# Three engines reordered in a fused attention kernel: row maxima, rotary products and residual sums

### Which function is being tuned?

```python
x = layernorm(x + attention1(x))        # one head of width 128, rotary, softmax over keys <= query + 1
for l in range(2):                      # DEPTH
    qkv = shift_token(x) @ wqkv[l]      # 8 heads of 64
    q, k = l2norm(q) * q_scale[l], l2norm(k) * k_scale[l]
    q, k = rotary_xpos(q, k)            # q * cos + rotate_half(q) * sin, both scaled by position
    x = x + local_attention(q, k, v) @ wo[l]      # windows of 64, each sees itself and the one before
    h = layernorm(shift_token(x)) * ln_g[l] + ln_b[l]
    a, g = split(h @ w1[l] + b1[l])
    x = x + (a * gelu(g)) @ w2[l] + b2[l]
return layernorm(x0 + x)                # x0 is the input of the two layers
```

### What does the change do?

Row maxima of the first attention: from tile 4 on, the banks ahead of the masked one are reduced by themselves behind a semaphore of their own, and the two results are joined in the operation that makes the bias. GpSimd splits the weights after tile 9 of the first attention instead of between the low parts of its operands. Local attention: VectorE makes the output copy right after the masking and then both sine halves; GpSimd makes the cosine product as keys and then queries, from tile 3 on after both sine halves instead of one; TensorE waits for the half that it needs. Second feed-forward: three residual sums stand ahead of hn_low(1) and the fourth ahead of the low parts of the first group; in both layers ScalarE makes hn_high(1) before the last two inverse roots. In the diff below declarations and the changed count of SyncE's wait are left out.

```diff
@@ -388,12 +390,11 @@
                     part = slice(GROUP * j, GROUP * (j + 1))
                     pool.wait_ge(s_qkh, 2 * j + s + 1)
                     g.tensor_tensor(lo[:, part], roped[:, s, :], hi[:, part].bitcast(F), ALU.subtract).then_inc(s_qkl, 1)
-            for j in range(2):
+            for j in range(GROUPS):
                 qk_low(j)
+            pool.wait_ge(s_o1, 10)
             split_wqkv(0)
-            qk_low(2)
             split_w12(0)
-            qk_low(3)
 
             def scale_cos(l, c):
                 rows = slice(CHUNK * c, CHUNK * (c + 1))
@@ -435,14 +436,16 @@
 
                 def front(t, T, u):
                     pool.wait_ge(s_scaled, 3 * (TILES // CHUNK * l + t // CHUNK + 1))
-                    if t >= 2:
-                        pool.wait_ge(s_ts, 2 * T + 1)
+                    if t >= 3:
+                        pool.wait_ge(s_ts, 2 * T + 2)
                     pool.wait_ge(s_qs, T + 1)
                     pool.wait_ge(s_ks, T + 1)
                     after(pool, s_tt, 2 * (T - 1))
-                    g.tensor_tensor(tc[u].rearrange("p (s h) d -> p s h d", s=2), qk_all[:, t].rearrange("p (s h) d -> p s h d", s=2),
-                                    scaled[:, 0, :, t:t + 1, :].to_broadcast([P, 2, HEADS, DH]),
-                                    ALU.mult).then_inc(s_tc, 1)
+                    for s in (1, 0):
+                        heads = slice(HEADS * s, HEADS * (s + 1))
+                        g.tensor_tensor(tc[u][:, heads, :], qk_all[:, t, heads, :],
+                                        scaled[:, 0, s, t:t + 1, :].to_broadcast([P, HEADS, DH]),
+                                        ALU.mult).then_inc(s_tc, 1)
                 for t in range(2):
                     stage(t, t % 2)
                 for t in range(TILES):
@@ -500,14 +503,15 @@
                     pool.wait_ge(s_fl, 2)
                     g.tensor_tensor(fin[64:128, a:N], x0[64:128, a + 1:N + 1], xb[64:128, a + 1:N + 1], ALU.add).then_inc(s_fl, 1)
                     pool.wait_ge(s_fl, 3)
+                if l == DEPTH - 1:
+                    pool.wait_ge(s_nlo, GROUPS * l + 1)
+                    for j in range(GROUPS - 1):
+                        residual_sum(j)
                 hn_low(1)
                 if l == DEPTH - 1:
-                    for j in range(GROUPS - 1):
-                        residual_sum(j)
+                    residual_sum(GROUPS - 1)
                 for j in range(GROUPS):
                     gated_low(GROUPS * l + j)
-                    if l == DEPTH - 1 and j == 0:
-                        residual_sum(GROUPS - 1)
                     if j + 2 < GROUPS:
                         hn_low(j + 2)
 
@@ -563,8 +567,10 @@
                     m += m % 2
                     q, k = (qt_hi[:, P * i:P * (i + 1)], qt_lo[:, P * i:P * (i + 1)]), (kt_hi[:, c:c + m], kt_lo[:, c:c + m])
                     for n_part, (a, b) in enumerate(((0, 0), (0, 1), (1, 0))):
-                        mm(ps[:, c // 512, 0:m], q[a], k[b], start=n_part == 0,
-                           stop=n_part == 2 and c // 512 not in masked, skip_group_check=True)
+                        ins = mm(ps[:, c // 512, 0:m], q[a], k[b], start=n_part == 0,
+                                 stop=n_part == 2 and c // 512 not in masked, skip_group_check=True)
+                    if c // 512 == masked[0] - 1:
+                        ins.then_inc(s_sf1, 1)
                 m = min(n - d, 512 - d % 512)
                 ins = mm(ps[:, d // 512, d % 512:d % 512 + m], ident_bf[:], mask1[:, 0:m], start=False, stop=True, skip_group_check=True)
                 if n - d > m:
@@ -664,7 +670,7 @@
 
                 def transposes(t, T, u, s, bank):
                     pe.wait_ge(s_ts, 2 * T + 2)
-                    pe.wait_ge(s_tc, T + 1)
+                    pe.wait_ge(s_tc, 2 * T + (1 if s else 2))
                     if s:
                         after(pe, s_xb, 2 * (T - 3))
                     else:
@@ -1006,13 +1012,14 @@
                 variance_log(2)
                 variance_log(3)
                 variance_log(4)
+                hn_high(1)
                 nc.scalar.preload_act_table(ACT.Exp)
                 inverse_root(2)
                 inverse_root(3)
                 nc.scalar.preload_act_table(ACT.Gelu)
                 for j in range(GROUPS):
                     J = GROUPS * l + j
-                    if j + 1 < GROUPS:
+                    if 0 < j < GROUPS - 1:
                         hn_high(j + 1)
                     gelu(J, 0)
                     gelu(J, 1)
@@ -1066,12 +1073,21 @@
                 v.tensor_tensor(roped[:, s, :], rope_tmp[:, 0, :], rope_tmp[:, 1, :], ALU.add).then_inc(s_qkt, 1)
 
             def maximum1(i):
+                scores = ps[:, 0:4, :].rearrange("p b n -> p (b n)")
+                col = slice(i % 2, i % 2 + 1)
+                unmasked = 512 * (i // 4)
+                after(dve, s_e1, i - 1)
+                if unmasked:
+                    dve.wait_ge(s_sf1, i - 3)
+                    v.tensor_reduce(nmax_full[:, col], scores[:, 0:unmasked], AX.X, ALU.max, negate=True).then_inc(s_mf1, 1)
                 dve.wait_ge(s_s1, i + 1)
-                after(dve, s_e1, i - 1)
-                v.tensor_reduce(nmax[:, i % 2:i % 2 + 1], ps[:, 0:4, :].rearrange("p b n -> p (b n)")[:, 0:keys1(i)],
-                                AX.X, ALU.max, negate=True).then_inc(s_m1, 1)
+                v.tensor_reduce(nmax[:, col], scores[:, unmasked:keys1(i)], AX.X, ALU.max, negate=True).then_inc(s_m1, 1)
                 dve.wait_ge(s_m1, i + 1)
-                v.tensor_scalar(bias[:, i % 2:i % 2 + 1], nmax[:, i % 2:i % 2 + 1], SCALE1, None, ALU.mult).then_inc(s_b1, 1)
+                if unmasked:
+                    dve.wait_ge(s_mf1, i - 3)
+                    v.tensor_scalar(bias[:, col], nmax[:, col], nmax_full[:, col], SCALE1, ALU.min, ALU.mult).then_inc(s_b1, 1)
+                else:
+                    v.tensor_scalar(bias[:, col], nmax[:, col], SCALE1, None, ALU.mult).then_inc(s_b1, 1)
 
             def residual1(i):
                 v.reciprocal(rinv[:, i % 2:i % 2 + 1], rsum[:, i % 2:i % 2 + 1]).then_inc(s_ri1, 1)
@@ -1262,16 +1278,15 @@
                         save_centred(2)
                     if t < TILES:
                         maximum(t, T, u)
-                    if t + 2 < TILES:
-                        times_sin(t + 2, T + 2, u, 0)
                     if t >= 2:
                         save_out(t - 2, T - 2, u)
                     if t == TILES:
                         save_centred(0)
+                    if t + 2 < TILES:
+                        times_sin(t + 2, T + 2, u, 0)
+                        times_sin(t + 2, T + 2, u, 1)
                     if t >= 2:
                         residual(t - 2, T - 2)
-                    if t + 2 < TILES:
-                        times_sin(t + 2, T + 2, u, 1)
                     if t < TILES:
                         invert_sums(t, T, u)
                 each_tile(0, TILES + 2, step)
```

More of the change, by code:

```diff
@@ L92, in build @@
         nmax = sb("nmax", [P, 2])
+        nmax_full = sb("nmax_full", [P, 2])
         bias = sb("bias", [P, 2])
@@ L151, in build @@
         s_s1, s_m1, s_b1, s_e1 = sem("scores1"), sem("max1"), sem("bias1"), sem("exp1")
+        s_sf1, s_mf1 = sem("scores1_unmasked"), sem("max1_unmasked")
         s_t1, s_pv1, s_ri1, s_o1 = sem("p1_transposed"), sem("out1"), sem("rinv1"), sem("res1")
@@ L308, in _ @@
                 if l + 1 < DEPTH:
-                    sp.wait_ge(s_tc, TILES * (l + 1))
+                    sp.wait_ge(s_tc, 2 * TILES * (l + 1))
                     sp.wait_ge(s_ts, 2 * TILES * (l + 1))
```

### What does the profiler show before the change?

One profiled execution on the slowest core, in us unless ns is written; L12 is line 12 of the kernel. 1 busy time (PEld: TensorE's weight loads), 2 busy tenths in 40 slices (PEclk: granted clock), 3 DMA queues, 4 the chain that ended last, 5 costly groups with the idle time before them and its releaser, 6 DMA issues.

```text
span 518.3 us, 12230 instructions
## 1 busy us (share of the span) xinstructions
PE 452.4 (87%) x4284; PEld 362.2 (70%) x4284; DVE 351.6 (68%) x1117; ACT 357.1 (69%) x1000; POOL 264.0 (51%) x247
## 2 busy tenths in 40 slices
PE   6777889997998699999988899995899999997692
PEld 3456778886776588888875676775788888864471
DVE  2676554557799767777765566997677777646356
ACT  2433443342898788888886967997888888869555
POOL 7653340001235376666634376981766666541961
PEclk9989999998899999999999899998999999998997
DMA  7424400000232522222247001333122222310002
GB/s 250 146 67 81 84 1 0 1 2 0 81 123 101 154 74 84 89 87 82 86 116 130 0 1 41 122 123 111 44 83 83 84 84 83 86 41 0 0 1 82
DMA packets 42184, 37.70 MB, mean 73 GB/s; under 512 B 21986, under 2 KB 28428, under 8 KB 42124
## 3 DMA queue, kind: packets, MB, share of 16 engines
q1 hardware_dynamic: 42124, 36.92, 24.4%
HBM read 27.47 MB, written 9.44 MB: 71 GB/s over the span
## 4 chain that ended last, share of the span: by engine, by line
PE 37%; DVE 33%; ACT 10%; issue 6%; POOL 4%; DVEq 0%; ACTq 0%; POOLq 0%
DVE big L1233 8%; PE ps L698 6%; PE ps L730 5%; PE ps L566 4%; DVE ss L1188 3%; DVE qk_all L1176 3%; DVE ss L1182 3%; PE ps L709 3%; DVE nmax L1071 3%; DVE ot L1245 3%; PE ps L586 2%; ACT big L928 2%; DVE big L1210 2%; PE ps L579 2%; PE ps L786 2%
## 5 line engine op out<-in xcount | busy, mean ns | idle before, releaser
L928 ACT ACTIVATE big<-big,smax 128x128 f32<-128x128 f32 x256 | 99.3, 390 | 19.9 <-DVE smax L1233 19.9
L443 POOL TENSOR_TENSOR big<-qk_all,scaled 128x1024 f32<-128x1024 f32 x32 | 77.1, 2408 | 52.9 <-DVE big L1210 34.0
L466 POOL TENSOR_TENSOR big<-big,sinv 128x1024 f32<-128x1024 f32 x32 | 60.7, 1897 | 37.8 <-DVE sinv L1239 37.7
L675 PE MATMUL ps<-ident,big 128*128 128x128 f32 x256 | 64.9, 293 | 8.0 <-DVE big L1210 2.5
L1233 DVE CUSTOM_DVE_ANT_0 big<-ps,mask,qinv 128x128 f32<-128x128 f32 x240 | 67.6, 347 | 4.1 <-PE ps L698 1.1
L675 PEld LDWEIGHTS ps<-ident,big 128*128 128x128 f32 x256 | 37.2, 145 | 16.5 <-issue 10.0
L928 ACT ACTIVATION_READ_ACCUMULATOR big<-big,smax 128x1 f32 x256 | 48.3, 189 | 0.0
L430 POOL CAST hs_hi<-x 128x128 fp32r<-128x128 f32 x16 | 4.7, 292 | 75.4 <-DVE x L1114 55.1
L586 PE MATMUL ps<-qk_all,big 128*128 128x128 f32 x272 | 37.7, 283 | 5.6 <-ACT big L864 2.8
L870 ACT ACTIVATE big<-ps,bias 128x129 f32<-128x129 f32 (+15 forms) x16 | 18.7, 1169 | 34.4 <-DVE bias L1074 34.4
L709 PE MATMUL ps<-ident,big 128*128 128x128 f32 x256 | 38.9, 274 | 3.5 <-POOL big L466 1.8
(11 more groups left out here) (166 smaller groups left out, 1248.6 us busy)
## 6 DMA issues: line engine op xcount, KB each, us to landing
v_dram<-v_tmp SPq DMA_DIRECT2D x32, 256.0 KB, 2.0
vs<-v_dram SPq DMA_DIRECT2D x32, 256.0 KB, 2.8
vm<-v_dram SPq DMA_DIRECT2D x62, 128.0 KB, 3.1
scaled<-in_xpos SPq DMA_DIRECT2D x8, 512.0 KB, 6.1
qk_all<-in_rope SPq DMA_DIRECT2D x4, 512.0 KB, 8.3
wqkv<-in_w_qkv SPq DMA_DIRECT2D x2, 768.0 KB, 4.5
big<-in_x SPq DMA_DIRECT2D x4, 256.0 KB, 7.1
out<-qk_all SPq DMA_DIRECT2D x4, 256.0 KB, 2.3
```

Source lines behind the costliest of these rows:

```text
L443: g.tensor_tensor(tc[u].rearrange("p (s h) d -> p s h d", s=2), qk_all[:, t].rearrange("p (s h) d -> p s h d", s=2), scaled[:, 0, :, t:t + ...
L466: g.tensor_tensor(pr.rearrange("p (b k) -> p b k", b=8), sc[u].rearrange("p (b k) -> p b k", b=8), sinv[:, :, None].to_broadcast([P, 8, P] ...
L675: mm(ps[:, bank, P * g:P * (g + 1)], cos[:, c:c + P], ident[:], is_transpose=True, start=True, stop=False)
L928: act_fn(sc[u][:, P * c:P * (c + 1)], sc[u][:, P * c:P * (c + 1)], ACT.Exp, scale=-1.0, bias=smax[:, u, c:c + 1], accum_out=ssum[:, c:c + ...
```

### How long did it take before?

| what | value |
|---|---|
| time, median of 3 runs | 519.38 us (519.23 to 521.17) |
| the profiled execution: its time, and its span | 520.14 us, 518.3 us |
| busy PE, DVE, ACT, POOL | 87%, 68%, 69%, 51% |
| chain that ended last, by engine | PE 37%, DVE 33%, ACT 10%, POOL 4% |
| local attention, scores of one tile to scores of the next | 6.36 us (220.47 to 226.83) |
| one step of it on the chain: sine half L1210, copy L1245, projection L730 | 0.60, 0.61, 1.13 us |
| scaling of the probabilities on POOL, L466 | 1897 ns each, 221.67 to 223.57; TensorE reads them at 224.56 |
| first layer, cosine of tile 2 on POOL, L443 | starts at 175.65, the first sine half at 174.82 |
| first attention, 12 score matmuls (four banks) on the chain | 2.43 us |
| v_tmp sum L1066 while POOL splits weights (at 26.03), and alone | 2.38, 0.69 us |

### What happened to the run time?

The kernel now needs 2.6% less time.

| kernel | median us (range) | ratio to the kernel before, 95% interval |
|---|---|---|
| before | 519.4 (519.23 to 521.17) | |
| with the change | 506.52 (505.46 to 507.58) | 0.9744 (0.9715 to 0.9774) |

12.9 us less; the profiled span went from 518.3 to 503.6 us. Later runs are told by their ratio to the kernel before, timed on the same chip: it took 520.59 us beside four of them, and 521.10 us beside the runs of the halves alone and of the cosine in one operation.

The account below looks back on a forecast made before the run. TensorE, almost never idle in local attention, was taken to bound its gain by its idle time. Terms of 5, 2, 3.5, 1.5, 5 and 0.5 us sum to 17.5 us; less 2 us for contention: 504 us, between 499 and 510.

Parts of the forecast that it names:

- The step of local attention: Local attention, output copy ahead of the sine halves: gain bounded by TensorE's idle time before the output projection, 5 us.
- The start of each layer: Local attention, tile 2: no wait for a sine, keys transposed after half a cosine; about 1 us a layer, 2 us.
- First attention: Row maxima from tile 4: whole banks reduced while the last is computed; about 0.3 us on 12 tiles, 3.5 us.
- Weight splits: Splits leave the projection phase, where one v_tmp sum took 2.38 us against 0.69: 1.5 us less.
- Second feed-forward: Residual sums of 3.82 us fit GpSimd's gap, so the second hn_lo comes near 485 us: 5 us less.
- the first feed-forward: The feed-forward part of the change was also to gain 0.5 us in the first feed-forward.
- Contention: VectorE and GpSimd slowing each other: 2 us given back from the summed gain.
- The way in which the time was to end slower: Local attention: stretched later cosine delays probabilities, 0.7 us in each of 28 steps, 527 us; slower by over 0.5%: 0.02.

### Why was the prediction right in sum, with terms off both ways?

The forecast was 504 us (499 to 510); 506.52 us was measured. The main cause of the outcome is that two parts of the local attention change work together: VectorE makes the output copy ahead of the sine products, and GpSimd hands over the keys' half of the cosine product first. A step of local attention fell from 6.36 to 6.07 us with both. With the new order alone on the kernel before it was 6.41 us (523.18 us in all, ratio 1.0051), with the halves alone 6.38 us (520.52 us, 0.9988), and with the whole change but the cosine in one operation 6.77 us (526.94 us, 1.0108): neither shortens a step without the other. With the local attention part put back the kernel took 517.22 us, ratio 0.9923 instead of 0.9744, a difference of 9.3 us; but of the 12.0 us between the two traces 7.1 us lie in the stages that this edit touches, and most of the rest in stages whose code is the same and whose length goes with TensorE's granted clock. So local attention and its projections are worth about 7 us, half of the span won, the early maxima 3.6 us and the feed-forward part 3 to 4 us.

That the sum came out near is luck in part. The forecast counted too much for the feed-forward and the weight splits, and too little for the steps and nothing for the projections.

**The step of local attention: right place, sized too small, condition missed.** The forecast held that TensorE is almost saturated, so that of the 0.60 us sine half in front of the copy only TensorE's own idle time comes back, 5 us in all. Ten steps in each layer alone gave 5.97 us (63.76 to 60.67 and 63.55 to 60.67), 0.30 us each, where the page listed 4.9 us over 32 tiles, 0.15 us each. The idle column was no upper bound: from the start of the transposes ahead of the projection to its own start TensorE took 0.77 us before and 0.43 after, and of that difference the column had listed 0.17 us. What the forecast did not see is that the order alone only moves the wait: with the sines later, the whole cosine ends at 221.74 us, after the scores at 221.54, and the step grew to 6.41 us. The halves were counted as a small help at the start of each layer; they are the condition for the gain.

**The start of each layer: 2 us forecast, about 1.6 found, hidden in one trace.** The forecast was that tile 2's cosine, freed of its wait for a sine, and keys transposed after half a cosine would bring about 1 us a layer. In the trace of the whole change the stage (last key save of the projection to the saved keys of tile 5) gained 0.11 us in layer 1 and lost 1.76 us in layer 2, where TensorE's granted clock was 0.76 from 356 to 360 us and 0.81 from 360 to 364, with scores that took 1.82 us instead of 1.03. With only the feed-forward part put back, and so the same code in this stage, it gained 0.71 and 0.89 us, at a granted clock of 1.00 throughout in layer 2. So the loss goes with the clock and not with the code. What the forecast left out is that the freed cosine runs beside the sine halves of tile 1, which took 1.53 and 1.60 us instead of 0.68 and 0.63. A wait that keeps the two apart made the stage only 0.6 us shorter in layer 2 (28.99 to 28.39 us) and no shorter in layer 1 (29.19 us): most of the contention fell into slack. One step had no term in the forecast: the projection ahead of this stage fell from 35.38 to 33.73 us and from 34.81 to 33.70, and with the cosine in halves as the only change it fell to 34.08 and 33.70.

**First attention: sum right, spread otherwise.** Forecast were 0.3 us on each of 12 tiles, 3.5 us. Between the biases of tile 6 and tile 15 the traces show 62.49 us before and 58.89 after, so 0.40 us on each of nine steps. The figure repeats: 62.5 in all three traces with one maximum, 58.9 in all five with two. Tiles 4 to 6 gained nothing (16.09 us from the bias of tile 3 to that of tile 6 before, 16.16 after): ahead of their maxima VectorE had been idle for 0.1 us at most, so that there was no wait to fill.

**Weight splits: too large.** 1.5 us forecast; the time to the bias of tile 6 fell by 0.57 us. The v_tmp sum lost most of its stretching (955 to 743 ns in the mean, eight of them: 1.7 us), but most of it wasn't on the chain. No run has the splits alone, and this stage is 2 to 3 us longer in three of the eight traces, whichever code they have; among the five others it is 50.5 us with the old code and 49.9 with the new.

**Second feed-forward: direction right, 5 us forecast, 2.9 measured.** With this part put back the stage to the end took 71.79 us against 67.97; over all traces the part is worth 3.7 us. In the first feed-forward, where 0.5 us were forecast, nothing shows (57.10 to 57.03); that stage's length varies by 2 us between traces, so half a microsecond can't be told. GpSimd's work moved as forecast: the second hn_lo (the low half of the third group's input) was to come near 485 us, and with the 11.8 us won ahead of this stage added back it came at 485.5. The step that failed is that TensorE would follow it. Before, TensorE waited 3.20 us for this operand; now it comes to it 2.39 us after it is ready, and only 1.2 us earlier in the stage than before. Two things held TensorE up, both ahead of its second group. The sums (4.43 us instead of 3.82) ran beside VectorE's scaling and shifting of the second group's input, times_rstd(1) and scale_shift(1), which took 1.79 and 1.40 us instead of 0.68 and 0.55; ScalarE's copy of that input, hn_high(1), now ahead of its table loads, waited for them, and gelu began 1.3 us later in the stage. With its first group done 1.1 us earlier in the stage, TensorE stood 4.19 us ahead of the second (1.79 before), and then ran at a granted clock of 0.50: eighteen matmuls from 468.34 to 475.39, 7.1 us, where the kernel before needed 4.4 us (478.86 to 483.28) at full clock. The kernel before had its low stretches in the first and third groups instead (0.57 from 470 to 474 us, 0.63 from 490 to 494), so how much of the missing 2 us the clock took is open.

**Contention: 2 us given back, not settled as a sum.** With two waits that keep GpSimd off VectorE the kernel took 503.68 us, ratio 0.968 instead of 0.9744; the traces tie 0.6 us of that to the start of layer 2, and 1.6 us to the second feed-forward, where the clock differs too. The way in which the time was to end slower, a later cosine holding up the probabilities, didn't occur: the scaling ended at 222.74 us, 0.3 us before TensorE turned to the probabilities at 223.05, near the 0.4 us forecast. The danger was real in another place, at the transposes of the keys: with the cosine in one operation the kernel took 526.94 us.

### What carries over to other kernels?

When a wait in front of a saturated engine is removed by moving work back, follow the moved work to its own reader: here the sines delayed the cosine, and the cosine the next transposes, and only handing that product over in halves, in the order in which they are read, made the step shorter (6.77 us with the product in one piece, 6.07 with the halves). Measure what a short stall in a dense matmul stream costs from start to start, as the idle column listed 0.17 us of 0.34, and look for the next wait before counting it. Before a stage's difference between two single traces is put down to the code, compare the granted clock in it. When work fills a gap of one engine, look at what its neighbour does in that gap.

### What did the hardware show that was not expected?

**Two engines, one instruction at a time.** At the end of the projection of layer 1, before, GpSimd's cosine of tile 1 runs from 161.28 for 2.41 us, and VectorE's first sine half of tile 0 meets it:

```profile
162.13 2.11 DVE L1210 TENSOR_TENSOR big<-qk_all,scaled 128x512 f32<-128x512 f32 x1
```

It ends at 164.24, 0.55 us after the cosine's end at 163.69: it had waited for nearly all of it. After, with the cosine in halves, the same sine comes as the first half ends, and it is GpSimd that takes longer (3.08 us for both halves, 2.51 us undisturbed):

```profile
157.25 0.69 DVE L1226 TENSOR_TENSOR big<-qk_all,scaled 128x512 f32<-128x512 f32 x1
```

The four traces with the cosine in one operation have 35.22 to 35.38 us in the first projection and 34.78 to 34.81 in the second, the four with halves 33.73 to 34.44 and 33.65 to 33.70: this is the 1.1 us and more a layer of the projection stage. The Trainium skill, page "SBUF — State Buffer", section "Who interferes with whom", says that a VectorE instruction with two SBUF inputs contends with a GpSimd instruction that reads SBUF, that the pair of ports which the two engines share is an exclusive lock, and that the order of issue decides who blocks. The traces agree: the sine waited for the remainder of one instruction, 2.11 us against 0.69. With GpSimd's instruction cut in two it took 0.69 us here, and 1.00 us where the halves were the only change. The masking operations, with one input in PSUM, kept their times beside GpSimd (347 ns in the mean before and after). scale_shift(1) did not, though one tile is its only large input: beside the residual sums it took 1.40 us instead of 0.55.

**The same stage at two lengths.** The first feed-forward was 57.03 to 57.38 us long in three traces, 58.59 to 58.62 us in four and 59.32 in one, and the lengths don't go by which kernel has hn_high(1) where. All have one short stretch at the low clock, and what differs is where it falls. In the trace of the whole change, where the stage begins at 252.59 us, it begins about 24 us later (0.54 from 276 to 278 us, 0.60 from 278 to 280, and 1.00 from 285 to 289); with the feed-forward part back, from 252.78 us on, about 32 us later (0.55 and 0.60 from 285 to 289). The two other short traces have it about 24 us into the stage too, and the four other long ones 31 to 33 us. Why the place matters is not shown. A difference of 1.5 us between two single traces of this kernel can be that alone, so terms are best taken from stages where several traces agree.
